# Expert stage of layer 1: statistics and 1/std of the relu's rows one step later in the hand-written software pipeline

## The chip, the cores and the metric

The kernel runs on one core of one Trainium2 chip, in one launch. The metric is device time in microseconds (us), the median of several executions. Engines: PE is TensorE (PEld its weight loads), DVE is VectorE, ACT is ScalarE, POOL is GpSimd, SP is SyncE, which issues the DMAs spoken of here. Each engine takes its own list of instructions strictly in order, and waits on semaphores that other engines raise.

## The reference, cut to what matters

Two layers of attention plus mixture of experts over 4 x 512 tokens of 128 channels, in float32. Only the expert part of layer 1 is touched:

```python
def _L1_ffn_ref(x, Wr, br, W1, b1, g1, be1, W2, b2, g2, be2):
    ...
    h = jnp.einsum('td,edf->etf', xt, W1) + b1[:, None, :]
    h = _layernorm(jax.nn.relu(h), g1, be1)
    y = jnp.einsum('etf,efd->etd', h, W2) + b2[:, None, :]
    y = _layernorm(jax.nn.relu(y), g2, be2)
    gate = (jax.nn.one_hot(idx, E, dtype=x.dtype) * probs[..., None]).sum(axis=1)
    out = jnp.einsum('te,etd->td', gate, y)
    return out.reshape(B, S, D)
```

E is 8 experts, each token has two, F is 512 and D is 128. `_layernorm` takes the mean off and divides by the root of the variance plus 1e-5.

## The kernel before, in words

The kernel first runs layer 0, then half of layer 1's attention, then layer 1's experts, then the other half of the attention. For the experts, the 4096 token-expert rows lie sorted by expert in DRAM (`sorted1`), in 40 tiles of 128 rows (`TILES1`), each of one expert. A table in SBUF tells each tile's expert, and the engines load it into registers to find weights and biases.

One tile goes through this path, each part on the engine named:

- SP loads the rows into `xs` (two buffers). PE turns them (L953), ACT copies them to `xsT` (L1008).
- PE multiplies them by W1 into `bank[par]`, 512 wide (L959). DVE adds the bias into `sg` (L1051). ACT takes the relu into `hh` (L1003).
- The layernorm of `hh` is folded behind the second product: its mean and scale are worked into the weights `w2_w` and `shift_rep` beforehand, and only 1/std of each row is needed later. DVE takes the row's statistics (`bn_stats`, L1029) and variance (`bn_aggr`, L1043), ACT the root (L997), DVE the reciprocal into `hrs` (L1055).
- PE turns `hh` in four transposes (`pe_hidden`, L726), ACT copies the result to `hT` (L993), PE multiplies by W2 into `bank[5]` (`pe_down`, L733, the down product). DVE multiplies that by 1/std and adds the shift into `yb` (L1061, the product in the words of the change).
- ACT takes the relu of `yb` (L1011), DVE its statistics and variance (L1032, L1045); root and reciprocal are taken with those of `hh`, two columns at once. POOL normalises and scales in four operations (L1083 to L1089), and SP stores the rows.

The order is written out by hand as a software pipeline. `run1` calls an engine's `step(j, s, q, i)` for every j: s = j % 2 chooses a double buffer, q = j % 4 a place in a group of four. Steps below 4 and the last ones are unrolled, the eight groups between are a hardware loop over i. At q = 0 the step loads the registers of the next four tiles (`quads`, L943 on DVE and PE). In step j the engines do, each in this order:

- PE: turns `hh` of tile j, turns the rows of tile j + 4, down product of tile j - 1, up product of tile j + 3.
- ACT: `hT` of tile j, the root, relu of tile j + 2, `xsT` of tile j + 4, relu of the product of tile j - 1.
- DVE: statistics of `hh` of tile j + 1 and of `yb` of tile j - 2, both variances, bias add of tile j + 2, the reciprocal, the product of tile j - 1.

The waits count: `M1.relu`, `M1.stat`, `M1.var`, `M1.sd` and `M1.rst` rise by one each time a relu, the statistics, the variances, the root or the reciprocal are done. Behind the reciprocal DVE waits for `M1.rst` of its own step, and only then goes on to the product, which reads slot `(q + 2) % 4` of the reciprocals: that of tile j - 1, written two steps earlier. `hrs` has four slots, `hst`, `hmv` and `hsd` two. POOL takes the same slots for the second column. DVE goes on to the attention after `M1.yg` has counted all 40 tiles.

Of the kernel before, what the change touches and what calls it, by code (L numbers as in the profile page):

```python
# [32 lines left out]
B, T, D = 4, 512, 128  # L33
# [10 lines left out]
TILES1 = (2 * NTOK + E * (P - 1)) // P  # L44
# [16 lines left out]
def two_layers(nc, x, wq0, bq0, wk0, bk0, wv0, bv0, w_router, w_up, w_gate, w_down, ws_up, ws_gate, ws_down,  # L61
               wq1, wk1, wv1, wo1, wr1, br1, w1, b1, g1, be1, w2, b2, g2, be2, out):
    ctx = ExitStack()
    with ctx:
        def sb(name, shape, dt=F32):
            return ctx.enter_context(nc.sbuf_tensor(name, shape, dt))
# [4 lines left out]
        bank = [ctx.enter_context(nc.psum_tensor(f"bank{i}", [P, 512], F32)) for i in range(8)]  # L71
# [118 lines left out]
        xs, xsT, yb, ys = [moe_rows[:, n, :, :] for n in range(4)]  # L190
        fold_rows = moe_rows[0:2, :, :, :].rearrange("p n a d -> p (n a d)")
        sg, hh = sm[:, 0, :, :], sm[:, 1, :, :]
# [3 lines left out]
        hst = sb("hst", [P, 2, 2, 6])  # L196
        hmv = sb("hmv", [P, 2, 2, 2])
        hsd = sb("hsd", [P, 2, 2])
        hrs = sb("hrs", [P, 4, 2])
# [137 lines left out]
        M0, M1 = Moe(0), Moe1()  # L337
# [361 lines left out]
        def par_count(k, par):  # L699

            if isinstance(k, int):
                return k // 2 + 1
            return ((k - par) >> 1) + 1
# [86 lines left out]
        def in_range(j, n):  # L790
            return not isinstance(j, int) or 0 <= j < n
# [129 lines left out]
        def run1(eng, step, first, stop):  # L921

            def of(j, k, i=None):
                step(j, k % 2, k % 4, j // 4 if i is None else i)

            j = first
            while j < 4:
                of(j, j)
                j += 1
            with eng.Fori(1, TILES1 // 4 - 1) as i:  # L930
                for k in range(4):
                    of(4 * i + k, k, i)
            for j in range(TILES1 - 4, stop):
                of(j, j)

        def ok1(j):
            return in_range(j, TILES1)
# [49 lines left out]
        def moe1_act(act):  # L987
            def step(j, s, q, i):
                if ok1(j):
                    act.wait_ge(M1.ht, j + 1)  # L990
                    if not isinstance(j, int) or j >= 2:
                        act.wait_ge(M1.dn, j - 1)
                    nc.scalar.activation(hT[:, s, :, :].rearrange("p c t -> p (c t)"), bank[4][:, :], ACT.Copy).then_inc(M1.hte, 1)  # L993
                if not isinstance(j, int) or -1 <= j < TILES1 + 2:

                    act.wait_ge(M1.var, j + 2)
                    nc.scalar.activation(hsd[:, s, :], hmv[:, s, :, 1], ACT.Sqrt, bias=eps[:, :]).then_inc(M1.sd, 1)  # L997
                if ok1(j + 2):
                    act.wait_ge(M1.add, j + 3)
                    if not isinstance(j, int) or j >= 0:  # L1000
                        act.wait_ge(M1.ht, j + 1)
                        act.wait_ge(M1.stat, j + 1)
                    nc.scalar.activation(hh[:, s, :], sg[:, s, :], ACT.Relu).then_inc(M1.relu, 1)  # L1003
                if ok1(j + 4):
                    act.wait_ge(M1.xt, j + 5)
                    if not isinstance(j, int) or j >= -2:
                        act.wait_ge(M1.u, j + 3)
                    nc.scalar.activation(xsT[:, s, :], bank[6][:, 0:P], ACT.Copy).then_inc(M1.xe, 1)  # L1008
                if ok1(j - 1):
                    act.wait_ge(M1.yz, j)  # L1010
                    nc.scalar.activation(yb[:, 1 - s, :], yb[:, 1 - s, :], ACT.Relu).then_inc(M1.yr, 1)  # L1011
            run1(act, step, -4, TILES1 + 2)

        def expert_of(eng, j):
            return eng.value_load(expert1[0:1, bass.ds(j, 1)], min_val=0, max_val=E - 1)

        def moe1_dve(dve):
            held = {}

            def step(j, s, q, i):  # L1020
                h, y = ok1(j + 1), ok1(j - 2)
                if not ok1(j):
                    e = expert_of(dve, j + 2) if ok1(j + 2) else None
                    e_out = expert_of(dve, j - 1) if ok1(j - 1) else None
                if not isinstance(j, int) or -1 <= j < TILES1 + 2:

                    if h:
                        dve.wait_ge(M1.relu, j + 2)
                        i1 = nc.vector.bn_stats(hst[:, s, 0, :], hh[:, 1 - s, :])  # L1029
                    if y:  # L1030
                        dve.wait_ge(M1.yr, j - 1)
                        i1 = nc.vector.bn_stats(hst[:, s, 1, :], yb[:, s, :])  # L1032
                    i1.then_inc(M1.stat, 1)
                    if ok1(j):
                        if q == 0:
                            held.update(quads(DVE_ENGINE, i, OUT))
                        e, e_out = held[BIAS][q], held[OUT][q]
                    dve.wait_ge(M1.stat, j + 2)
                    if not isinstance(j, int) or j >= 4:
                        dve.wait_ge(M1.ym, j - 3)  # L1040
                    nc.vector.memset(turnstile[:, 2:3], 0.0)
                    if h:
                        i1 = nc.vector.bn_aggr(hmv[:, s, 0, :], hst[:, s, 0, :])  # L1043
                    if y:
                        i1 = nc.vector.bn_aggr(hmv[:, s, 1, :], hst[:, s, 1, :])  # L1045
                    i1.then_inc(M1.var, 1)
                if ok1(j + 2):
                    dve.wait_ge(M1.u, j + 3)
                    if not isinstance(j, int) or j >= 0:
                        dve.wait_ge(M1.relu, j + 1)  # L1050
                    nc.vector.tensor_tensor(sg[:, s, :], bank[s][:, :], b1_rep[:, bass.ds(e, 1), :].rearrange("p a h -> p (a h)"),  # L1051
                                            ALU.add).then_inc(M1.add, 1)
                if not isinstance(j, int) or -1 <= j < TILES1 + 2:
                    dve.wait_ge(M1.sd, j + 2)
                    nc.vector.reciprocal(hrs[:, q, :], hsd[:, s, :]).then_inc(M1.rst, 1)  # L1055
                    dve.wait_ge(M1.rst, j + 2)
                if ok1(j - 1):
                    dve.wait_ge(M1.dn, j)
                    if not isinstance(j, int) or j >= 3:
                        dve.wait_ge(M1.yg, j - 2)  # L1060
                    nc.vector.scalar_tensor_tensor(yb[:, 1 - s, :], bank[5][:, 0:D], hrs[:, (q + 2) % 4, 0:1],  # L1061
                                                   shift_rep[:, bass.ds(e_out, 1), :].rearrange("p a d -> p (a d)"),
                                                   ALU.mult, ALU.add).then_inc(M1.yz, 1)
            link(dve, nc.vector.memset(hmv[:, :, :, :], 1.0))
            run1(dve, step, -3, TILES1 + 2)

        def moe1_pool(pool):
            held = []

            def step(j, s, q, i):  # L1070

                if q == 0:
                    held[:] = nc.values_load_multi_w_load_instructions(
                        expert1[0:1, bass.ts(i, 4)], engines=[POOL_ENGINE], min_val=0, max_val=E - 1,
                        skip_runtime_bounds_check_because=CLAMPED)[1]
                e = held[q]
                g = g2_rep[:, bass.ds(e, 1), :].rearrange("p a d -> p (a d)")
                z = be2_rep[:, bass.ds(e, 1), :].rearrange("p a d -> p (a d)")
                if not isinstance(j, int) or j >= 2:
                    pool.wait_ge(M1.st[s], 16 * (par_count(j, s) - 1))  # L1080
                pool.wait_ge(M1.rst, j + 4)
                v = yb[:, s, :]
                nc.gpsimd.tensor_tensor(v, v, hmv[:, s, 1, 0:1].broadcast_to([P, D]), ALU.subtract).then_inc(M1.ym, 1)  # L1083
                pool.wait_ge(M1.ym, j + 1)
                nc.gpsimd.tensor_tensor(v, v, hrs[:, (q + 2) % 4, 1:2].broadcast_to([P, D]), ALU.mult).then_inc(M1.yn, 1)
                pool.wait_ge(M1.yn, j + 1)
                nc.gpsimd.tensor_tensor(ys[:, s, :], v, g, ALU.mult).then_inc(M1.yg, 1)
                pool.wait_ge(M1.yg, j + 1)
                nc.gpsimd.tensor_tensor(ys[:, s, :], ys[:, s, :], z, ALU.add).then_inc(M1.ye, 1)  # L1089
            pool.wait_ge(L[1].table, 1)  # L1090
            pool.wait_ge(s_g2, 32)
            run1(pool, step, 0, TILES1)
# [4 lines left out]
        def link(dve, ins):  # L1097

            chain[0] += 1
            ins.then_inc(s_dve, 1)  # L1100
            dve.wait_ge(s_dve, chain[0])
# [715 lines left out]
```

## Time and profile before

| what | value |
|---|---|
| median of three runs | 672.46 us (672.12 to 674.56) |
| the profiled execution's own time | 676.91 us |
| its span, first to last instruction | 675.1 us |
| PE busy | 642.6 us, 95% of the span |
| DVE busy | 469.7 us, 70% |
| ACT busy | 418.0 us, 62% |
| POOL busy | 193.6 us, 29% |

The span is the time between the first and the last instruction of the profiled execution; its own time holds in addition what lies around them. Busy time is the sum of the instructions' own times on an engine, over all stages of the kernel, so it hides what limits one stage. Matmuls are pipelined and their ends are modelled: a busy PE is not PE at its peak.

### The profile page before, as it was taken

The numbers are of one execution on the slowest core, as the hardware profiler recorded it, in microseconds if no ns is written. First come the engines' busy times: TensorE is split into PE (matmuls) and PEld (weight loads), VectorE is DVE, ScalarE is ACT, GpSimd is POOL, SyncE is SP. The second block draws the span as 40 slices with busy tenths as digits, with TensorE's granted clock in tenths as the row PEclk, the third lists the DMA queues.
The fourth block names the chain that finished last, engine by engine and source line by source line (L and its number), as shares of the span: only waits on it lengthen the run. The fifth ranks groups of instructions, "written<-read, shape, count | busy, mean of one in ns | idle before, by whom it ended". The sixth has DMA issues, their size and how long they took to land.

```text
span 675.1 us, 16342 instructions
## 1 busy us (share of the span) xinstructions
PE 642.6 (95%) x4716; PEld 421.7 (62%) x4717; DVE 469.7 (70%) x1756; ACT 418.0 (62%) x1140; POOL 193.6 (29%) x317
## 2 busy tenths in 40 slices
PE   5999999998999999999999799999889999999996
PEld 3666777766675656565656376766656565656563
DVE  5474555547938887777777688888857676767675
ACT  3433443356547676767676576666666777776763
POOL 1044000057200057500000056666667690000000
PEclk9899999999889999999999799999999999999999
DMA  9991111115820001100000011111112100000001
GB/s 290 288 268 44 40 44 43 32 39 149 321 64 1 2 32 52 52 0 0 0 0 0 19 41 51 51 47 50 33 37 55 52 0 0 0 0 0 1 18 47
DMA packets 47873, 38.23 MB, mean 57 GB/s; under 512 B 4883, under 2 KB 41555, under 8 KB 47702
## 3 DMA queue, kind: packets, MB, share of 16 engines
q1 hardware_dynamic: 44326, 31.20, 15.4%
q0 software_dynamic: 3072, 6.30, 3.2%
q8 instruction: 22, 0.36, 0.2%
q10 hardware_dynamic: 432, 0.20, 0.1%
q14 instruction: 21, 0.17, 0.1%
HBM read 25.35 MB, written 12.33 MB: 56 GB/s over the span
## 4 chain that ended last, share of the span: by engine, by line
PE 70%; DVE 16%; issue 6%; ACT 5%; DVEq 1%; DMA 1%; POOL 1%; POOLq 0%; ACTq 0%
PE bank L415 11%; PE bank L400 11%; PE bank L452 10%; PE bank L352 7%; PE bank L373 5%; PE bank L477 5%; DVE sm L1051 4%; PE bank L733 3%; ACT sm L1003 3%; PE bank L720 3%; PE bank L718 2%; PE bank L747 2%; PE bank L748 2%; PE bank L757 2%; DVE hst L1029 2%
## 5 line engine op out<-in xcount | busy, mean ns | idle before, releaser
L563 ACT ACTIVATE pr<-sm,nmax 128x128 f32<-128x128 f32 (+3 forms) x272 | 149.9, 552 | 26.4 <-DVE nmax L624 24.7
L624 DVE CUSTOM_DVE_ANT_0 sm<-bank,maskw 128x128 f32<-128x128 f32 (+3 forms) x272 | 121.3, 488 | 14.5 <-issue 11.6
L644 DVE SCALAR_TENSOR_TENSOR resid<-bank,rinv,resid 128x128 f32<-128x128 f32 x264 | 74.1, 342 | 55.2 <-PE bank L477 48.4
L569 ACT ACTIVATE prT<-bank 128x512 f32<-128x512 f32 x100 | 58.3, 583 | 81.7 <-PE bank L415 81.6
L415 PE MATMUL bank<-ident,pr 128*128 128x128 f32 x680 | 97.6, 281 | 4.2 <-DVE prT L430 2.1
L415 PEld LDWEIGHTS bank<-ident,pr 128*128 128x128 f32 x680 | 74.6, 142 | 38.5 <-issue 19.3
L400 PE MATMUL bank<-kT,qT 64*64 64x128 f32 (+3 forms) x1024 | 91.9, 451 | 0.0
L452 PE MATMUL bank<-prT,vv 128*64 128x128 f32 (+3 forms) x512 | 76.0, 439 | 0.0
L733 PE MATMUL bank<-wreg,hT 128*128 x496 | 69.5, 283 | 3.4 <-DVE moe_rows L1061 2.8
L452 PEld LDWEIGHTS bank<-prT,vv 128*64 128x64 f32 x512 | 31.7, 136 | 55.0 <-issue 55.0
L733 PEld LDWEIGHTS bank<-wreg,hT 128*128 128x128 f32 x496 | 60.1, 191 | 8.4 <-issue 5.3
L352 PE MATMUL bank<-xn_parts,stage_qk 128*128 128x512 f32 x192 | 53.0, 411 | 1.4 <-DVE moe_rows L1061 0.8
L1083 POOL TENSOR_TENSOR moe_rows<-moe_rows,hmv 128x128 f32<-128x128 f32 x40 | 16.0, 401 | 127.1 <-DVE hrs L1055 127.1
L726 PEld LDWEIGHTS bank<-ident,sm 128*128 128x128 f32 x248 | 30.4, 141 | 33.1 <-issue 31.7
L563 ACT ACTIVATION_READ_ACCUMULATOR pr<-sm,nmax 128x1 f32 x272 | 50.9, 187 | 0.0
L430 DVE COPY prT<-bank 128x512 f32<-128x512 f32 x72 | 48.1, 668 | 1.7 <-PE bank L415 1.7
L1416 POOL DMA_INDIRECT sorted<-xn,pos x32 | 31.3, 977 | 61.6 <-DVE pos L1286 52.1
L352 PEld LDWEIGHTS bank<-xn_parts,stage_qk 128*128 128x128 f32 x192 | 33.5, 188 | 18.6 <-issue 12.9
L959 PE MATMUL bank<-wreg,moe_rows 128*128 x80 | 43.6, 628 | 0.0
L1419 POOL DMA_INDIRECT xn<-made,get x16 | 15.3, 958 | 83.9 <-DVE gates L1221 79.6
L477 PEld LDWEIGHTS bank<-stage_wo,yT 64*128 64x128 f32 x512 | 31.1, 187 | 12.9 <-issue 10.8
L477 PE MATMUL bank<-stage_wo,yT 64*128 64x128 f32 x512 | 37.2, 285 | 1.2 <-ACT yT L597 1.2
(200 smaller groups left out, 1077.7 us busy)
## 6 DMA issues: line engine op xcount, KB each, us to landing
moe_rows<-sorted SPq DMA_DIRECT2D x62, 64.0 KB, 1.8
made<-moe_rows SPq DMA_DIRECT2D x62, 64.0 KB, 1.6
sorted<-zeros SPq DMA_DIRECT2D x1, 2560.0 KB, 16.2
wreg<-in_L_ffn_W_dram SPq DMA_DIRECT2D x1, 2048.0 KB, 11.4
wreg<-in_L_ffn_b_dram SPq DMA_DIRECT2D x1, 2048.0 KB, 15.9
wreg<-in_L_ffn_w_gate_dram SPq DMA_DIRECT2D x1, 1792.0 KB, 8.9
wreg<-in_L_ffn_w_up_dram SPq DMA_DIRECT2D x1, 1792.0 KB, 13.2
wreg<-in_L_ffn_w_down_dram SPq DMA_DIRECT2D x7, 256.0 KB, 7.4
```

The lines of the kernel that those rows point to most:

```text
L352: mm = nc.tensor.matmul(bank[n][:, :], stage_qk[:, w, n, :], v[:, t], start=(k == 0), stop=(k == 2))
L400: mm = nc.tensor.matmul(scores_at(qt, h)[half * 64:half * 64 + 64, :], qT[d, par, q], kT[d, par, 0:n], start=True, stop=True)
L415: mm = nc.tensor.transpose(bank[4 + g % 2][:, at:at + P], pr[:, par, h, q_off(qt) + kt * P:q_off(qt) + (kt + 1) * P], ident[:, :])
L430: return copy(dst, src)
L452: mm = nc.tensor.matmul(bank[6][d, kt * P:T], vv[:, par, kt, d], prT[:, h, K_OFF[kt]:K_OFF[kt] + (QT - kt) * P], start=(n == 0), stop=(n = ...
L477: mm = nc.tensor.matmul(out[:, bass.ts(qt, P)], yT[d, bass.ts(qt, P)], stage_wo[d, :], start=True, stop=True)
L563: nc.scalar.activation(pr[:, par, h, q_off(qt):q_off(qt) + n], sm[:, qt % 2, h, 0:n], ACT.Exp, bias=nmax[:, par, c:c + 1], scale=-1.0, acc ...
L569: copy_turned(A, g, lambda d, s: nc.scalar.activation(d, s, ACT.Copy)).then_inc(A.tc[g], 1)
L624: nc.vector.tensor_tensor_reduce(sm[:, qt % 2, h, 0:n], scores_at(qt, h), maskw[:, T - n:T], A.scale, 3e38, ALU.add, ALU.min, nmax[:, par, ...
L644: ins = nc.vector.scalar_tensor_tensor(t, out_bank(A, h)[:, bass.ts(qt, P)], rinv[:, 2 * qt + h:2 * qt + h + 1], t, ALU.mult, ALU.add)
L733: mm = nc.tensor.matmul(bank[5][:, 0:D], hT[:, par, c, :], weights(c), start=(c == 0), stop=(c == HC - 1))
L959: nc.tensor.matmul(bank[par][:, :], xsT[:, par, :], w1_w[:, bass.ds(e, 1), :].rearrange("p a h -> p (a h)"), start=True, stop=True).then_i ...
```

## The change

The relu's statistics, variance, root and reciprocal move one step later. In step j DVE now takes the statistics of `hh` of tile j (in place of tile j + 1), so `M1.stat`, `M1.var`, `M1.sd` and `M1.rst` start counting at step 0 in place of -1, and every wait on them asks for one less. The product of tile j - 1 in step j reads slot `(q + 3) % 4`, which the reciprocal of step j - 1 has written, and the wait for that reciprocal now stands with the product and asks for count j, the preceding step's. Nothing that is computed changes.

```diff
--- before.py
+++ after.py
@@ -991,9 +991,9 @@
                     if not isinstance(j, int) or j >= 2:
                         act.wait_ge(M1.dn, j - 1)
                     nc.scalar.activation(hT[:, s, :, :].rearrange("p c t -> p (c t)"), bank[4][:, :], ACT.Copy).then_inc(M1.hte, 1)
-                if not isinstance(j, int) or -1 <= j < TILES1 + 2:
-
-                    act.wait_ge(M1.var, j + 2)
+                if not isinstance(j, int) or 0 <= j < TILES1 + 2:
+
+                    act.wait_ge(M1.var, j + 1)
                     nc.scalar.activation(hsd[:, s, :], hmv[:, s, :, 1], ACT.Sqrt, bias=eps[:, :]).then_inc(M1.sd, 1)
                 if ok1(j + 2):
                     act.wait_ge(M1.add, j + 3)
@@ -1018,15 +1018,15 @@
             held = {}
 
             def step(j, s, q, i):
-                h, y = ok1(j + 1), ok1(j - 2)
+                h, y = ok1(j), ok1(j - 2)
                 if not ok1(j):
                     e = expert_of(dve, j + 2) if ok1(j + 2) else None
                     e_out = expert_of(dve, j - 1) if ok1(j - 1) else None
-                if not isinstance(j, int) or -1 <= j < TILES1 + 2:
+                if not isinstance(j, int) or 0 <= j < TILES1 + 2:
 
                     if h:
-                        dve.wait_ge(M1.relu, j + 2)
-                        i1 = nc.vector.bn_stats(hst[:, s, 0, :], hh[:, 1 - s, :])
+                        dve.wait_ge(M1.relu, j + 1)
+                        i1 = nc.vector.bn_stats(hst[:, s, 0, :], hh[:, s, :])
                     if y:
                         dve.wait_ge(M1.yr, j - 1)
                         i1 = nc.vector.bn_stats(hst[:, s, 1, :], yb[:, s, :])
@@ -1035,7 +1035,7 @@
                         if q == 0:
                             held.update(quads(DVE_ENGINE, i, OUT))
                         e, e_out = held[BIAS][q], held[OUT][q]
-                    dve.wait_ge(M1.stat, j + 2)
+                    dve.wait_ge(M1.stat, j + 1)
                     if not isinstance(j, int) or j >= 4:
                         dve.wait_ge(M1.ym, j - 3)
                     nc.vector.memset(turnstile[:, 2:3], 0.0)
@@ -1050,15 +1050,15 @@
                         dve.wait_ge(M1.relu, j + 1)
                     nc.vector.tensor_tensor(sg[:, s, :], bank[s][:, :], b1_rep[:, bass.ds(e, 1), :].rearrange("p a h -> p (a h)"),
                                             ALU.add).then_inc(M1.add, 1)
-                if not isinstance(j, int) or -1 <= j < TILES1 + 2:
-                    dve.wait_ge(M1.sd, j + 2)
+                if not isinstance(j, int) or 0 <= j < TILES1 + 2:
+                    dve.wait_ge(M1.sd, j + 1)
                     nc.vector.reciprocal(hrs[:, q, :], hsd[:, s, :]).then_inc(M1.rst, 1)
-                    dve.wait_ge(M1.rst, j + 2)
                 if ok1(j - 1):
+                    dve.wait_ge(M1.rst, j)
                     dve.wait_ge(M1.dn, j)
                     if not isinstance(j, int) or j >= 3:
                         dve.wait_ge(M1.yg, j - 2)
-                    nc.vector.scalar_tensor_tensor(yb[:, 1 - s, :], bank[5][:, 0:D], hrs[:, (q + 2) % 4, 0:1],
+                    nc.vector.scalar_tensor_tensor(yb[:, 1 - s, :], bank[5][:, 0:D], hrs[:, (q + 3) % 4, 0:1],
                                                    shift_rep[:, bass.ds(e_out, 1), :].rearrange("p a d -> p (a d)"),
                                                    ALU.mult, ALU.add).then_inc(M1.yz, 1)
             link(dve, nc.vector.memset(hmv[:, :, :, :], 1.0))
@@ -1078,7 +1078,7 @@
                 z = be2_rep[:, bass.ds(e, 1), :].rearrange("p a d -> p (a d)")
                 if not isinstance(j, int) or j >= 2:
                     pool.wait_ge(M1.st[s], 16 * (par_count(j, s) - 1))
-                pool.wait_ge(M1.rst, j + 4)
+                pool.wait_ge(M1.rst, j + 3)
                 v = yb[:, s, :]
                 nc.gpsimd.tensor_tensor(v, v, hmv[:, s, 1, 0:1].broadcast_to([P, D]), ALU.subtract).then_inc(M1.ym, 1)
                 pool.wait_ge(M1.ym, j + 1)
```

Start of DVE's list in the stage, from the registers of the second bias add on (`bank1` is the up product's bank of tile 1, `hst` the statistics, `hrs` the reciprocals):

```order
 L1015 ISA x2
-L1029 BN_STATS hst<-sm 128x6 [waits m1_relu]
-L1041 MEMSET turnstile 128x1 [waits m1_stats]
-L1043 BN_AGGR hmv<-hst 128x2
 L1051 ISA [waits m1_up]
 L1051 TENSOR_TENSOR sm<-bank1,wreg 128x512
-L1055 RECIPROCAL hrs<-hsd 128x2 [waits m1_roots]
-L1029 BN_STATS hst<-sm 128x6 [waits m1_relu,m1_roots_inverted]
+L1029 BN_STATS hst<-sm 128x6 [waits m1_relu]
 L943 TENSOR_LOAD quads1
```

The statistics of tile 0, with variance and reciprocal, stood between the first two bias adds; they now come behind the second, in step 0, and no reciprocal is waited for ahead of them. In the steps that follow the list of names stays the same, since only the tile that L1029 reads has changed.

Start of ACT's list in the stage, from the first relu on (`bank4` holds the turned `hh`, `bank6` the turned rows):

```order
 L1003 ACTIVATE sm<-sm 128x512 [waits m1_biased]
 L1008 ACTIVATE moe_rows<-bank6 128x128 [waits m1_up,m1_rows_turned]
+L1003 ACTIVATE sm<-sm 128x512 [waits m1_biased]
+L1008 ACTIVATE moe_rows<-bank6 128x128 [waits m1_up,m1_rows_turned]
+L993 ACTIVATE hT<-bank4 128x512 [waits m1_hidden_turned]
 L997 ACT_TABLE_LOAD
-L997 ACTIVATE hsd<-hmv,eps 128x2 [waits m1_variances]
-L1003 ACTIVATE sm<-sm 128x512 [waits m1_biased]
-L1008 ACTIVATE moe_rows<-bank6 128x128 [waits m1_up,m1_rows_turned]
-L993 ACTIVATE hT<-bank4 128x512 [waits m1_hidden_turned]
 L997 ACTIVATE hsd<-hmv,eps 128x2 [waits m1_variances]
```

The load of ACT's table for the root, and the first root with it, moved from ahead of the second relu to behind the first copy of `hT`. PE's list is the same in both kernels.

## Rows read from the trace of the kernel before

**Rows 1.** The page's first line.

```profile
span 675.1 us, 16342 instructions
```

**Rows 2.** Busy time by stretch of 10 us; columns as in the first line.

```profile
core 0: us, PE busy (x) PEld busy (x) DVE busy (x) ACT busy (x) POOL busy (x), PEclk, DMA share, GB/s
370.00:380.00 10.00, 6.50 (x40) 2.62 (x33) 6.58 (x28) 5.55 (x17) 0.00 (x0) 0.86 0.02 7
380.00:390.00 10.00, 9.38 (x35) 4.89 (x35) 6.67 (x19) 6.58 (x16) 0.00 (x0) 0.80 0.12 33
...
430.00:440.00 10.00, 9.98 (x58) 7.03 (x58) 8.26 (x31) 6.67 (x18) 6.21 (x15) 1.00 0.16 46
```

**Rows 3.** Chain that ended last, 428 to 439 us: start us, us, what.

```profile
428.25 0.70 DVE sm L1051
428.97 0.64 ACT sm L1003
429.63 0.40 DVE hst L1029
...
430.24 0.28 DVE hst L1032
...
430.84 0.70 DVE sm L1051
...
439.00 0.70 DVE sm L1051
```

**Rows 4.** Timeline of a plain step, DVE and ACT: start us, us, instruction, idle before.

```profile
431.56 0.63 ACT L1003 ACTIVATE sm<-sm 128x512 f32<-128x512 f32 x1 [0.43 <-DVE sm L1051]
...
431.75 0.35 DVE L1061 SCALAR_TENSOR_TENSOR moe_rows<-bank,hrs,raw_all 128x128 f32<-128x128 f32 x1 [0.15 <-DVE hrs L1055]
...
432.10 0.26 ACT L1008 ACTIVATE moe_rows<-bank 128x128 f32<-128x128 f32 x1
...
432.23 0.69 DVE L1029 BATCH_NORM_STATS2 hst<-sm 128x6 f32<-128x512 f32 x1
432.26 0.30 ACT L1011 ACTIVATE moe_rows<-moe_rows 128x128 f32<-128x128 f32 x1
```

**Rows 5.** Timeline of PE alone in two steps.

```profile
431.92 0.60 PE L726 MATMUL bank<-ident,sm 128*128 128x128 f32 x4
432.50 0.30 PE L953 MATMUL bank<-ident,moe_rows 128*128 128x128 f32 x1
432.78 1.15 PE L733 MATMUL bank<-wreg,hT 128*128 x8
...
434.63 0.60 PE L726 MATMUL bank<-ident,sm 128*128 128x128 f32 x4
435.07 0.27 PE L953 MATMUL bank<-ident,moe_rows 128*128 128x128 f32 x1
435.23 1.15 PE L733 MATMUL bank<-wreg,hT 128*128 x8
...
437.08 0.60 PE L726 MATMUL bank<-ident,sm 128*128 128x128 f32 x4
```

**Rows 6.** Timeline at the stage's end, PE and DVE.

```profile
488.24 1.15 PE L733 MATMUL bank<-wreg,hT 128*128 x8 [0.73 <-DVE moe_rows L1061]
...
489.61 0.35 DVE L1061 SCALAR_TENSOR_TENSOR moe_rows<-bank,hrs,raw_all 128x128 f32<-128x128 f32 x1 [0.21 <-PE bank L733]
```

**Rows 7.** Timeline at the stage's start, ACT and PE.

```profile
382.39 1.28 ACT L997 ACT_TABLE_LOAD   x1
...
383.89 0.62 ACT L1003 ACTIVATE sm<-sm 128x512 f32<-128x512 f32 x1
...
384.94 0.60 ACT L993 ACTIVATE hT<-bank 128x512 f32<-128x512 f32 x1 [0.27 <-PE bank L726]
...
386.28 0.63 ACT L1003 ACTIVATE sm<-sm 128x512 f32<-128x512 f32 x1 [0.43 <-DVE sm L1051]
...
387.22 0.30 PE L953 MATMUL bank<-ident,moe_rows 128*128 128x128 f32 x1 [0.62 <-ACT moe_rows L1008]
```

**Rows 8.** Timeline, PE's first instruction of the stage.

```profile
377.56 0.45 PE L953 MATMUL bank<-ident,moe_rows 128*128 128x128 f32 x1 [3.04 <-DVE expert L1299]
```

## The prediction

> **What bounds the kernel now.** I read first the page's head and the busy time by stretch [rows 1, 2]. The change touches only the second expert stage, which starts near 377 us and hands over to attention near 495 us; there TensorE (PE) looks full: 9.98 of 10 us busy from 430 to 440 us, at the full clock. Matmul ends are modelled, so I looked next at the chain of waits that ended last, in the middle of the stage [rows 3]. It does not run through PE. It goes round between VectorE and ScalarE: bias add (L1051), relu (L1003), the relu's statistics (L1029), the product's statistics (L1032), the next add. One step of this ring is 430.84 - 428.25 = 2.59 us, put together, start to start, from add to relu 0.72, relu to L1029 0.66, L1029 to L1032 0.61 and L1032 to the next add 0.60. Four steps, one of which loads VectorE's registers, take 439.00 - 428.25 = 10.75 us. With three plain steps of 2.60 the load step is 2.95: the load costs 0.35. The reader is to see that L1029 sits in the ring only because it takes the row that ScalarE has just made: it starts at 432.23, where the relu of 431.56 (0.63 long) has just ended [rows 4].
>
> What is PE's own pace? Four transposes (L726) start at 434.63 us, the next four at 437.08 [rows 5]: 2.45 us, with L953 0.44 and L733 0.60 after the first. A step earlier L953 came 0.58 after the transposes (432.50 - 431.92); it began 0.14 after the ScalarE copy L1008 had ended (432.10 + 0.26 [rows 4]). So PE waits for the ring, though it looks busy.
>
> **The change part by part.** *The statistics one step later.* L1029 now reads the row whose relu ran two steps earlier on ScalarE. That wait is over before VectorE gets there, and the ring is cut. What is late next? Per step:
>
> - VectorE alone: L1029 to L1032 0.61, to the add 0.60, add to product 0.91 (431.75 - 430.84), and product to L1029, today 0.48 with the wait for the relu. Without it I estimate 0.27: the product is 0.35 long, and L1032 starts 0.08 before L1029's 0.69 are over. Sum 2.39.
> - The product's wait: L1061 sits idle 0.15 us behind the reciprocal of its own step [rows 4]. With the preceding step's reciprocal that wait is long over: at most 0.15 saved, at least nothing. VectorE alone then needs 2.24 to 2.39.
> - A shorter ring remains through ScalarE's order: add to relu 0.72, relu to copy L1008 0.54, copy to the product's relu L1011 0.16, its 0.30 and about 0.03 of handover, then L1032 to the next add 0.60: 2.35.
> - PE alone: 2.45. It is the longest, so the plain step should become 2.45.
>
> *A ring over two steps, which the change brings to the front.* VectorE now arrives early and must wait for the down product L733 before L1061. At the stage's end, where this already happens, L1061 starts 1.37 us after L733 (489.61 - 488.24) [rows 6]. Queued behind it on VectorE are both statistics, the add and the next reciprocal; behind the add come relu and copy on ScalarE, and PE's L953 waits for that copy: 1.37 + 0.27 + 0.61 + 0.60 + 0.72 + 0.54 + 0.26 + 0.14 = 4.51 us from L733 to the L953 of two steps on. With 0.48 from L1061 to L1029, as today, it is 4.72. PE's own pace allows 2 x 2.45 - 0.16 = 4.74 (0.16 from L953 to L733). Plain steps just fit. The load step does not: 0.35 more makes 4.86 to 5.07, which is 0.12 to 0.33 late. I take 0.30, nearer the upper end, because the register load and the loop's branch are also queued behind the waiting product. Four steps: 4 x 2.45 + 0.30 = 10.10. Ends: 9.80 (load hidden), and 10.40 (load paid in full, and a pace of 2.51 in place of 2.45: 10.05 + 0.35).
>
> The stage has 40 tiles; its regular part is nine groups of four. Gain 9 x (10.75 - 10.10) = 5.85 us, between 9 x 0.35 = 3.2 and 9 x 0.95 = 8.6.
>
> *The start.* The step before tile 0 loses its statistics, root and reciprocal. On VectorE that is off the path: the transposes of tile 0 come behind PE work at the half clock [rows 2]. On ScalarE it moves the table load. Today the load (382.39, 1.28 us) runs while ScalarE waits for an add [rows 7]; in the new order it stands behind the first L993 (384.94) and ahead of the third relu. That relu ran at 386.28. From the load's start to the relu behind load and root are 383.89 - 382.39 = 1.50; L993 (0.60 long) frees ScalarE after about 0.51: 384.94 + 0.51 + 1.50 = 386.95. PE's L953 at 387.22 already waits 0.62 us for the copy behind that relu, so PE goes later by 0.67. Bounds: nothing, or the whole 1.28. I take 0.7.
>
> *The rest.* Root, reciprocal and turnstile memset run 42 times instead of 43; the one less of each lay at the start, beside PE. Tile 39's statistics move into the drain, where L1032 waits for ScalarE anyway. GpSimd's waits are renumbered and fall in the same step; at 6.21 of 10 us busy [rows 2] it has room for steps of 2.45. The SyncE queue moves nothing: loads wait for transposes, stores for GpSimd.
>
> Sum: -5.85 + 0.7 = about -5.1 us. Against the profiled execution (676.91 us, span 675.1 [rows 1]) that is 671.8. The median of the three runs, 672.46, is 4.45 below that execution; there I forecast **667.4**. The case's own range: 672.46 - 8.6 = 663.9 to 672.46 - 3.2 + 1.28 = 670.5.
>
> **The rivals.** *PE is already full* (0.14). If the 9.98 is literal, cutting the ring only turns ScalarE's delay into an equal one on PE: gain nothing, start 0.7, 673.2 us. Against it stand the two L953 distances, 0.58 and 0.44. The Trainium skill, "Trainium Kernel Development and Optimization", Performance Expectations, calls matmul busy time a bad measure and load-weights busy time a good one. By that rule PE, at 7.03 of 10 us for weight loads [rows 2], has room and the step can shrink; the trace agrees.
>
> *The clock falls again* (0.07). PE stood idle 3.04 us before L953 at 377.56 [rows 8], and the granted clock averaged 0.86 and 0.80 in the two stretches from 370 to 390 us [rows 2]: 10 us at 0.86 hold 2.8 at half, at 0.80 they hold 4.0; together 6.8 us at 1.2 instead of 2.4 GHz. The new wait at the start, 0.62 + 0.7 = 1.3 us, lies right behind that. If it brings as long a spell again, 6.8 us at half speed cost 3.4: 670.8 us. Against it: 1.3 is well under 3.04. The Trainium skill, "TensorE: Matmul & The Clock Gate", Part 1, has the half clock as the default, which activity lifts and idleness brings back. By that rule a longer wait right here speaks against the change; the trace agrees on the fall at the stage's start and shows none after a wait of this size.
>
> *Slower: the two-step ring pays for every step* (0.09). The wait for L733 stops VectorE at L1061 with its register work (addresses, the loop's branch) still to come. If what the load step shows, 0.35, is paid in each step, the ring from L733 to L733 is 4.72 + 0.28 (432.78 - 432.50, L953 to L733 where PE waited) + 2 x 0.35 = 5.70, or 2.85 a step instead of 10.75 / 4 = 2.69: 40 x 0.16 + 0.7 = +7.1, 679.6 us. It decides from an extra of 0.19 a step on (5.00 + 2 x 0.19 = 2 x 2.69). For it speaks that this work may run today in the time spent waiting for the relu; against it, that VectorE passes a similar wait in each step now, for the reciprocal, and still goes on 0.48 later.
>
> **How the numbers follow.** The forecast case has 0.70. A measurement of this kernel can tell about 0.5% from no change: the bounds are 669.1 and 675.8. Faster: 0.65 of the 0.70, whose upper end alone crosses 669.1. Within: 0.05 + 0.14 + 0.07 = 0.26. Slower: 0.09. The range goes from 663.9, the forecast case's lower end, to 673.3, which takes in the second fall of the clock and the full PE; outside lie the slower case and about as much again for sizes beyond both ends.
>
> **What would show it.** Right: transposes L726 some 2.45 us apart in plain steps and about 10.1 for four; the idle time before L1061 no longer ended by the reciprocal but by L733; no wait of L1029 for L1003; the chain in the middle of the stage on PE's lines; the L953 of 387.22 near 387.9, after a wait of about 1.3 us; clock 1.00 after 390 us. Wrong in size: four steps at 10.4 or more, with L953 still behind L1008 in every step. Wrong in kind: four steps at 10.75 with PE's own distances unchanged, or L1061 to L1029 grown beyond 0.5 us in plain steps.

## The result and the profile after

The changed kernel takes 669.44 us in the median of 8 executions (667.53 to 671.28), the kernel before 672.29 us (8 executions). The ratio is 0.9936, with a 95% interval of 0.9918 to 0.9954: 3.1 to 5.5 us less. That ratio is not the quotient of the two medians, which lie 2.85 us apart. The forecast was 667.4 us on a level of 672.46, or 5.1 us less. Executions of both kernels fall into groups by the granted clock, so a median moves with the group that is drawn more often; executions at like clock are compared under the last experiment.

The profiled execution:

```profile
span 669.5 us, 16336 instructions
```

Busy time by stretch, with the columns of [rows 2]:

```profile
380.00:390.00 10.00, 7.79 (x41) 4.78 (x41) 6.36 (x20) 7.00 (x16) 0.00 (x0) 0.99 0.09 27
430.00:440.00 10.00, 9.82 (x61) 7.10 (x60) 8.61 (x31) 7.04 (x21) 6.64 (x17) 1.00 0.18 52
480.00:490.00 10.00, 7.58 (x49) 5.89 (x47) 4.08 (x22) 5.26 (x12) 7.44 (x18) 0.83 0.11 33
```

In the middle of the stage PE's busy time has hardly moved (9.98 before, 9.82 now), though it does more tiles in the same time. That column would not have told the gain. The clock is 0.99 in 380 to 390 us, where it was 0.80, and 0.83 in 480 to 490 us, at the stage's end.

The chain that ended last, in the middle of the stage (start us, us, what):

```profile
429.81 1.10 PE bank L733 x8
...
431.11 0.35 DVE moe_rows L1061
431.46 0.50 DVE hst L1029
...
431.98 0.28 DVE hst L1032
...
432.68 0.56 DVE sm L1051
...
433.41 0.07 DVE moe_rows L1061
...
433.57 0.23 issue
...
433.91 0.06 DVE hst L1029
...
434.80 0.35 DVEq L943
...
435.63 0.70 DVE sm L1051
...
436.89 0.27 ACT moe_rows L1008
...
437.20 0.33 PE bank L953
```

The ring of [rows 3] is gone: no step from a relu to L1029 is left. In its place stands a long ring that leaves PE at the down product L733, passes twice through VectorE's order and comes back over ScalarE's copy L1008 to PE's L953. PE alone in the same steps:

```profile
429.10 0.60 PE L726 MATMUL bank<-ident,sm 128*128 128x128 f32 x4
...
429.74 1.15 PE L733 MATMUL bank<-wreg,hT 128*128 x8
...
431.59 0.60 PE L726 MATMUL bank<-ident,sm 128*128 128x128 f32 x4
...
432.14 1.06 PE L733 MATMUL bank<-wreg,hT 128*128 x8
...
433.89 0.60 PE L726 MATMUL bank<-ident,sm 128*128 128x128 f32 x4
...
434.58 1.15 PE L733 MATMUL bank<-wreg,hT 128*128 x8
...
436.43 0.60 PE L726 MATMUL bank<-ident,sm 128*128 128x128 f32 x4
437.20 0.33 PE L953 MATMUL bank<-ident,moe_rows 128*128 128x128 f32 x1 [0.17 <-ACT moe_rows L1008]
437.42 1.15 PE L733 MATMUL bank<-wreg,hT 128*128 x8
...
439.27 0.60 PE L726 MATMUL bank<-ident,sm 128*128 128x128 f32 x4
```

Transposes follow each other by 2.49, 2.30, 2.54 and 2.84 us: 10.17 for the four, where it was 10.75. The profile lists one wait of PE among them, that of L953 at 437.20. Over the eight turns of the loop, from the transposes of tile 4 (393.13 us) to those of tile 36 (474.60), four steps take 10.18; before it was 10.74 (394.20 to 480.15). All figures for four steps below are taken in this way.

VectorE's reciprocal and product in the same four steps:

```profile
430.78 0.15 DVE L1055 RECIPROCAL hrs<-hsd 128x2 f32<-128x2 f32 x1
431.11 0.35 DVE L1061 SCALAR_TENSOR_TENSOR moe_rows<-bank,hrs,raw_all 128x128 f32<-128x128 f32 x1 [0.18 <-DVE hrs L1055]
...
433.29 0.15 DVE L1055 RECIPROCAL hrs<-hsd 128x2 f32<-128x2 f32 x1
433.41 0.35 DVE L1061 SCALAR_TENSOR_TENSOR moe_rows<-bank,hrs,raw_all 128x128 f32<-128x128 f32 x1
...
436.24 0.15 DVE L1055 RECIPROCAL hrs<-hsd 128x2 f32<-128x2 f32 x1
436.31 0.33 DVE L1061 SCALAR_TENSOR_TENSOR moe_rows<-bank,hrs,raw_all 128x128 f32<-128x128 f32 x1
...
438.61 0.15 DVE L1055 RECIPROCAL hrs<-hsd 128x2 f32<-128x2 f32 x1
438.79 0.35 DVE L1061 SCALAR_TENSOR_TENSOR moe_rows<-bank,hrs,raw_all 128x128 f32<-128x128 f32 x1
```

At 436.31, where L733 is long over, the product starts 0.07 us after the reciprocal. In the other three steps it starts 0.12 to 0.33 after it, and each time 0.21 or 0.22 us after L733's modelled end (429.74 + 1.15, 432.14 + 1.06, 437.42 + 1.15): there it waits for L733. The profile names the reciprocal at 431.11, but the program no longer asks there for the reciprocal of its own step, and the chain comes from L733.

The start, as in [rows 7]:

```profile
383.34 0.60 ACT L993 ACTIVATE hT<-bank 128x512 f32<-128x512 f32 x1 [0.68 <-PE bank L726]
...
383.95 1.28 ACT L997 ACT_TABLE_LOAD   x1
...
385.45 0.61 ACT L1003 ACTIVATE sm<-sm 128x512 f32<-128x512 f32 x1
...
386.37 0.30 PE L953 MATMUL bank<-ident,moe_rows 128*128 128x128 f32 x1 [1.66 <-ACT moe_rows L1008]
```

The table load stands between L993 and the third relu, and PE's L953 waits 1.66 us for the copy behind that relu, where it waited 0.62.

### The profile page after: what moved, and what is told of

Read it like the earlier page. It is cut to its first block, busy times and chain, and to the rows that moved or that the text cites. A ratio compares the mean times of both kernels' runs of the same rounds, so it can differ in the third digit from the quotient of the medians.

```text
span 669.5 us, 16336 instructions
## 1 busy us (share of the span) xinstructions
PE 637.8 (95%) x4716; PEld 421.7 (63%) x4717; DVE 466.2 (70%) x1754; ACT 415.7 (62%) x1139; POOL 193.9 (29%) x317
## 4 chain that ended last, share of the span: by engine, by line
PE 77%; DVE 11%; issue 6%; ACT 3%; POOL 1%; DVEq 1%; DMA 1%; POOLq 0%; ACTq 0%
PE bank L400 11%; PE bank L415 11%; PE bank L452 10%; PE bank L352 7%; PE bank L733 6%; PE bank L373 5%; PE bank L477 5%; PE bank L720 3%; PE bank L718 2%; PE bank L747 2%; PE bank L748 2%; PE bank L726 2%; PE bank L757 2%; DVE sm L1051 2%; PE bank L959 2%
## 5 line engine op out<-in xcount | busy, mean ns | idle before, releaser
L733 PE MATMUL bank<-wreg,hT 128*128 x496 | 68.5, 281 | 2.6 <-DVE moe_rows L1061 2.0
L733 PEld LDWEIGHTS bank<-wreg,hT 128*128 128x128 f32 x496 | 60.1, 191 | 6.6 <-issue 4.3
```

The costliest lines, as they stand in the source:

```text
L733: mm = nc.tensor.matmul(bank[5][:, 0:D], hT[:, par, c, :], weights(c), start=(c == 0), stop=(c == HC - 1))
```

## The experiments

| kernel | median us | ratio to before, 95% | four steps, us |
|---|---|---|---|
| before | 672.29 beside the changed kernel; 673.9, 673.7 and 673.9 in the later comparisons | 1 | 10.74 |
| changed | 669.44 | 0.9936 (0.9918 to 0.9954) | 10.18 |
| changed, again | 669.72 | 0.9938 (0.9919 to 0.9958) | 10.18 |
| later statistics alone | 671.66 | 0.9966 (0.9949 to 0.9983) | 10.27 |
| the wait alone | 674.08 | 1.0012 (0.9994 to 1.0030) | 10.74 |
| table load early | 669.26 | 0.9925 (0.9904 to 0.9946) | 10.18 |
| register load ahead | 668.04 | 0.9921 (0.9899 to 0.9943) | 10.13 |
| no registers on VectorE | 660.70 | 0.9824 (0.9785 to 0.9863) | 9.35 |
| copy first | 663.77 | 0.9847 (0.9821 to 0.9872) | 9.58 |
| copy first, table load early | 661.46 | 0.9818 (0.9792 to 0.9843) | 9.58 |
| the same, loop of eight steps | 661.97 | 0.9809 (0.9784 to 0.9834) | 9.52 |
| before, copy first | 674.70 | 1.0002 (0.9978 to 1.0026) | 10.65 |

**Later statistics alone.** The changed kernel, with the old wait put back as well:

```diff
                     nc.vector.reciprocal(hrs[:, q, :], hsd[:, s, :]).then_inc(M1.rst, 1)
+                    dve.wait_ge(M1.rst, j + 1)
```

> The changed kernel, but with VectorE's wait for the reciprocal of its own step put back behind the reciprocal: the later statistics alone. Theory (the cut of the relu ring made the gain; the new bound is a ring from the down product L733 over two VectorE steps, relu and copy to PE's L953): the product L1061 again starts 0.31 us after the reciprocal; in the ring that counts once per four steps, where it starts 0.12 after it now, so four steps go from 10.18 to about 10.4, some 1.5 us more than the changed kernel and still about 3 us less than the kernel before. Rival (the removed wait made the gain): back to the time of the kernel before, four steps near 10.75.

Four steps are 10.27 and not 10.4. From 427 to 440 us the chain here holds lines of VectorE alone, so with the wait VectorE itself is the bound, and not the expected ring through L733. Of the 0.56 us that the whole change takes from four steps, 0.47 come with the later statistics. The product again waits for the reciprocal, 7.5 us in 38 waits. The time is 1.9 us over the changed kernel's 669.72, more than the eight turns give (8 x 0.09 = 0.7); the intervals just meet, and the rest stays open.

**The wait alone.** The kernel before, in which the product asks for the reciprocal that it reads:

```diff
                     nc.vector.reciprocal(hrs[:, q, :], hsd[:, s, :]).then_inc(M1.rst, 1)
-                    dve.wait_ge(M1.rst, j + 2)
                 if ok1(j - 1):
+                    dve.wait_ge(M1.rst, j)
                     dve.wait_ge(M1.dn, j)
```

> The kernel before, with only the product's wait changed: it asks for the reciprocal that it reads, of two steps earlier, and VectorE no longer stops for that of its own step. Theory: the ring add, relu, relu's statistics, add stays, four steps remain at 10.7 to 10.75, time within 0.2% of the kernel before; L1061 starts 0.1 us after the reciprocal and VectorE then waits longer for the relu. Rival (the wait made the gain): 2 to 4 us less than the kernel before.

Four steps stay at 10.74 and the time does not move. The waits that the profile names on VectorE change their place: before L1061 they fall from 6.8 us (39 waits) to 0.4, before L1029 they grow from 2.9 us (10 waits for the relu) to 14.8 (39). A wait beside the ring was removed, and the ring's own wait took it over.

**Table load early.** The changed kernel, with a root of a dummy column ahead of the stage:

```diff
+            nc.scalar.activation(warm[:, :], eps[:, :], ACT.Sqrt)
             moe1_act(act)
```

> The changed kernel, with one root of a dummy column on ScalarE ahead of the stage, so that the table load runs while ScalarE waits for PE. Theory: the load in the way cost 1.3 us of PE's 1.66 us wait at its L953 of tile 5; that wait falls below 0.5 us and the time by about 1.3 us. Rival (the start is made up for by the slack later, or PE is late for its clock anyway): no change, within 0.3 us, four steps as before at 10.2.

PE's wait for the copy is 0.24 us now:

```profile
383.65 0.30 PE L953 MATMUL bank<-ident,moe_rows 128*128 128x128 f32 x1 [0.24 <-ACT moe_rows L1008]
```

The wait behaved as forecast, and the start is shorter: from the transposes of tile 0 to those of tile 4 it takes 9.01 us (381.40 to 390.41), where the changed kernel takes 10.43 in both of its profiles. That is 1.4 less, and 1.3 were forecast; four steps stay at 10.18. The time alone, at 0.9925 against 0.9938 for the changed kernel, does not tell a gain of 0.9 us from none; with the copy first, below, the same edit goes from 0.9847 to 0.9818, 2 us, where the intervals still overlap.

**Register load ahead.** The changed kernel, with the load of the next four tiles' registers between the two statistics:

```diff
                         i1 = nc.vector.bn_stats(hst[:, s, 0, :], hh[:, s, :])
+                    if ok1(j) and q == 0:
+                        held.update(quads(DVE_ENGINE, i, OUT))
                     if y:
...
-                        if q == 0:
-                            held.update(quads(DVE_ENGINE, i, OUT))
```

> The changed kernel, with VectorE's register load moved ahead of the wait for the product's relu, beside L1029. Theory: the load step's statistics to add, 1.72 us now, falls to about 1.35; the ring that ends at L953 once in four steps is shorter by that, four steps go from 10.18 to 9.8 to 9.9, some 2.5 to 3 us less in eight rounds. Rival (PE is full at 2.54 a step): four steps stay at 10.18, time unchanged within 0.3%.

This missed: four steps 10.13, only 0.06 less. VectorE's timeline of the load step (L1034 is here the product's statistics):

```profile
430.75 0.69 DVE L1029 BATCH_NORM_STATS2 hst<-sm 128x6 f32<-128x512 f32 x1 [0.15 <-issue]
431.67 0.29 DVE L1034 BATCH_NORM_STATS2 hst<-moe_rows 128x6 f32<-128x128 f32 x1 [0.22 <-issue]
432.11 0.06 DVE L1041 MEMSET turnstile<- 128x1 f32 x1 [0.15 <-DVE hst L1034]
...
432.43 0.69 DVE L1051 TENSOR_TENSOR sm<-bank,wreg 128x512 f32<-128x512 f32 x1
```

L1029 to the add is 1.68 us, where it is 1.72 in the changed kernel (433.91 to 435.63 in the chain above) and 1.30 in a plain step (431.38 to 432.68). The load and its register work take 0.67 us of VectorE's instruction queue in the chain, and what stands behind it there, now L1034, comes 0.92 us after L1029 and no longer 0.61. The cost was moved, not hidden.

**No registers on VectorE.** Bias and shift of expert 0 for every tile, so that the output is no longer the layer's (the unrolled steps take 0 as well):

```diff
-                        if q == 0:
-                            held.update(quads(DVE_ENGINE, i, OUT))
-                        e, e_out = held[BIAS][q], held[OUT][q]
+                        e, e_out = 0, 0
```

> The changed kernel, with VectorE taking bias and shift of expert 0 for every tile, so that it loads and computes no registers for them (the computation is changed there; PE still uses each tile's own expert). Theory (the two-step VectorE ring with load step and loop branch is the bound): four steps go from 10.18 to about 9.7, 3 to 4 us less than the changed kernel. Moving the load within the step gave only 0.06, since it then held up L1032 instead: if that is the right reading, taking it away must give the whole 0.4. Rival (PE is full at 2.54 a step): 10.18 and no change.

Four steps fall to 9.35, more than forecast. The chain from 425 to 440 us has no other engine left in it:

```profile
by line: PE bank L733 39.5%; PE bank L959 37.3%; PE bank L726 20.4%; PE bank L953 5.1%
```

This is PE's own pace, 2.34 us a step on average. PE is full here, and it was not in either kernel at 2.54 and 2.69. Load and register work on VectorE are worth at least 0.83 us in four steps in the changed kernel; since PE bounds then, it may be more.

**Copy first.** The changed kernel, in which ScalarE copies the turned rows ahead of the relu (the copy's two waits go with it):

```diff
+                if ok1(j + 4):
+                    ...
+                    nc.scalar.activation(xsT[:, s, :], bank[6][:, 0:P], ACT.Copy).then_inc(M1.xe, 1)
                 if ok1(j + 2):
                     ...
                     nc.scalar.activation(hh[:, s, :], sg[:, s, :], ACT.Relu).then_inc(M1.relu, 1)
-                if ok1(j + 4):
-                    ...
-                    nc.scalar.activation(xsT[:, s, :], bank[6][:, 0:P], ACT.Copy).then_inc(M1.xe, 1)
```

> The changed kernel, with ScalarE's copy L1008 of the turned rows put ahead of the relu L1003 in each step. PE's L953 then no longer waits for a copy that stands behind VectorE's add, and the ring is cut at ScalarE. Theory: the next bounds are VectorE alone (about 2.2, 2.45, 2.65 and 2.2 us in the four steps) and PE alone (2.30 to 2.45): four steps 9.5 to 9.8, 3 to 5 us less than the changed kernel. Rival 1 (PE is full): 10.18, no change. Rival 2 (the copy now holds up the relu, since it waits for PE's L953): relu later, L726 waits for it, four steps above 10.18 and the time higher.

Four steps are 9.58 and the time is 6 us under the changed kernel's on the same chip. The ring ended at the copy, as the chain had shown; with the copy ahead of what comes from VectorE, PE no longer waits for it. VectorE alone is the next bound:

```profile
429.38 0.69 DVE L1029 BATCH_NORM_STATS2 hst<-sm 128x6 f32<-128x512 f32 x1 [0.15 <-issue]
...
430.76 0.06 DVE L1041 MEMSET turnstile<- 128x1 f32 x1 [0.49 <-DVE hst L1032]
...
431.08 0.69 DVE L1051 TENSOR_TENSOR sm<-bank,wreg 128x512 f32<-128x512 f32 x1
...
432.00 0.68 DVE L1029 BATCH_NORM_STATS2 hst<-sm 128x6 f32<-128x512 f32 x1
...
434.21 0.68 DVE L1029 BATCH_NORM_STATS2 hst<-sm 128x6 f32<-128x512 f32 x1
```

From 425 to 440 us the chain holds lines of VectorE alone. A plain step is 2.21 us (432.00 to 434.21), and the profile lists no wait in it for another engine. The load step is 2.62 (429.38 to 432.00); before L1041 the engine stands still for 0.49 us while the registers come.

**Copy first and table load early.** Both edits.

> Copy ahead of the relu and the table load ahead of the stage together. Theory: the two gains add, about 1.3 us less than with the copy alone at the start and the same four steps; lowest time of all so far, some 664 us on the scale of a kernel before at 672.3. Rival: with the quicker start PE's clock falls or rises at another place and takes the 1.3 us back.

With the loop of eight steps, below, which cannot be told from it, it is the quickest that computes the layer: 0.9818 of the kernel before, about 12 us less, and 8 us less than the changed kernel on the same chip.

**Loop of eight steps.** The same, with two groups in each turn of the loop:

```diff
-            with eng.Fori(1, TILES1 // 4 - 1) as i:
-                for k in range(4):
-                    of(4 * i + k, k, i)
+            with eng.Fori(0, (TILES1 // 4 - 2) // 2) as i:
+                for k in range(8):
+                    of(8 * i + 4 + k, k, 2 * i + 1 + k // 4)
```

> Copy ahead of the relu and early table load, and the hardware loop takes eight steps a turn in place of four. Theory: VectorE alone bounds these steps (9.58 for four), and its loop branch costs 0.24 us between L1061 and L1029 once per turn; half the turns less is 4 x 0.24 = 1 us less than the variant with the four-step loop. Rival: the branch is hidden behind the product, or the longer body costs instruction fetches: no gain or a loss.

Four steps go from 9.58 to 9.52, half of the forecast 0.12; the times cannot be told apart.

**Before, copy first.** The kernel before with the copy's edit alone.

> The kernel before, with only ScalarE's copy L1008 put ahead of the relu L1003. Theory: the ring of the kernel before (add, relu, relu's statistics, product's statistics, add) does not contain the copy, so four steps stay at 10.7; time within 0.5% of the kernel before. The copy's place pays only once the statistics have left the ring. Rival (the copy's place alone makes the gain of the last variant): 5 us or more less than the kernel before.

As forecast: ratio 1.0002, four steps 10.65. The same edit that is worth 6 us behind the change is worth nothing that the time shows without it, since the copy is not in the old ring.

**The changed kernel again.**

> The changed kernel itself, on the same chip as the other three, as the level to compare them with. Theory: again 0.4 to 0.7% under the kernel before, four steps 10.18; the executions fall into groups some 1.9 us apart, the one with the fuller granted clock the quicker.

Ratio 0.9938 and four steps 10.18, as before. Four executions at a mean granted clock of 0.995 took 667.7 to 668.0 us, four at 0.990 took 670.1 to 670.5; the kernel before on this chip took 671.8 to 672.1 in four at 0.994 and 674.3 to 674.8 in four at 0.989. At like clock the change is worth 4.1 to 4.2 us. In this repeated profile the clock is 1.00 in 480 to 490 us; the kernel before with the copy first, which lacks the change, shows 0.82 there. So the 0.83 of the first profile does not belong to the change.

## Why the prediction was right, and where it was not

The time, 669.44, lies in the range and on the forecast side; the gain, 3.1 to 5.5 us, holds the forecast 5.1, and its middle of 4.3 is 0.8 less.

- **The bound.** Right, and shown: the ring of add, relu, L1029 and L1032 was the limit. The later statistics alone bring 0.47 of 0.56 us; the product's wait without them brings nothing.
- **PE has room.** Right. The rival that PE is full falls with no registers (9.35) and with the copy first (9.58).
- **The plain step becomes 2.45 because PE alone is the longest.** This step failed. The row chosen for PE's pace (434.63 to 437.08 [rows 5]) held 0.15 us that PE does not need. PE alone needs 2.30 (431.59 to 433.89), and 2.34 on average where nothing else bounds it (no registers). The four steps are 2.49, 2.30, 2.54 and 2.84: one at PE's pace and three above it, where the prediction had three at the pace and one above.
- **The ring over two steps.** Right in its links, wrong in its span. VectorE does wait for L733, in three steps of four, but the chain passes through only one of these waits in a turn of the loop. The ring takes in two VectorE steps and three of PE: from L733 at 429.74, 1.37 to L1061, 0.27 to L1029, 0.60 to L1032, 0.70 to the add, 0.73 to the next L1061, 0.50 to L1029, 1.72 to the add, 1.26 to the copy, 0.31 to L953 at 437.20, 7.46 in all. Links taken from rows held: 1.37, and 0.27 for the product to L1029; L1032 to the add was 0.70 in place of 0.60.
- **The load step.** Mis-sized: 0.35 forecast, 0.42 measured (1.72 less 1.30), and the loop's branch adds 0.23 (0.50 less 0.27), for which the forecast only chose the upper end of 0.12 to 0.33. A pace too slow and a load too small made up for each other, which is luck: 10.10 forecast, 10.18 measured. Over eight turns that is 0.6 us less gain.
- **The start.** PE's wait was forecast at 1.3 us and is 1.66. In two profiles with nearly the same clock at the start (0.85 and 0.98 in the two stretches from 370 to 390 us, and 0.83 and 1.00), the wait alone (as fast as the kernel before) and the changed kernel again, the time from the first L953 to the transposes of tile 4 goes from 15.61 to 16.22 us: 0.6 later, 0.7 forecast. The early table load cuts the wait to 0.24.
- **The end.** Forecast as a ninth group with 0.65; from the transposes of tile 36 to the last GpSimd result it is 15.97 before and 15.56 now, 0.4.
- **The clock rival.** Not at the start: PE waited 1.66 us there and the clock stayed at 0.99. By the Trainium skill, "TensorE: Matmul & The Clock Gate", Part 1, idleness brings the half clock back; after this wait of 1.66 us no run here shows such a fall. At the stage's end the clock is another matter: in the first profile PE waited 0.53, 0.50, 0.98 and 0.93 us for L1061 and the clock was 0.50 in 486 to 488 us, while behind waits of 0.52, 0.50, 0.97 and 0.93 the repeated profile stays at 1.00. The prediction had named 1.00 for all of the time after 390 us.
- **The slower rival.** It did not come: L1061 to L1029 is 0.27 us in plain steps.
- **The signs.** L1029 waits for no relu any more, as named. Transposes 2.45 us apart and a chain on PE's lines did not come: the chain runs about as long through VectorE as through PE.

Summed from the same two profiles: start +0.6, eight groups -4.45 (85.90 to 81.45 us), end -0.4: 4.2 us less, as at like clock.

## What to carry to other kernels

Where an engine consumes in the same step what another has just made from its result, the two form a ring, and a full-looking third engine can hide it; take the consumer one step later and the ring opens. Before removing a wait, ask whether it lies in the ring: the product's wait stood beside it and gave nothing alone. After opening a ring, follow the new chain to the next in-order queue where an independent, early operation stands behind a late one; here the copy behind the relu was worth more than the change itself, and only after it.

## What the runs showed of the hardware

A register load in the middle of a step cost VectorE about the same in two places: 1.72 and 1.68 us from L1029 to the add, against 1.30 without. One loop branch lay between two VectorE instructions with 0.23 us. Executions of one kernel differ by 2.4 us with the mean granted clock at 0.995 and at 0.990, more than half of what this change moves.
